# Column tiles of 32 for every TensorE operation of a pair-weighted averaging kernel

## The diff under test

Each operation with a 128-column stationary operand is given as four with 32 columns, at output partitions 0, 32, 64 and 96: gate, projection, turning and output product. The columns that stream through stay 384, 256, 128 and 64. The order of the work, its waits and its results stay. For each of the four the high and low parts run outside, the four tiles inside, as in the averages.

```diff
--- before.py
+++ after.py
@@ -1016,9 +1016,12 @@
                     if s % 2 == 0 and a == 0:
                         wait(pe, xt_sb, it, R, s // 2 + 1)
                     wait(pe, g_sb, it, 2 * PERIOD, 2 * s + a)
-                    half = slice(D + a * P, D + (a + 1) * P)
-                    mm(ps_g[:, 0:N], wvg_hi[:, half], xt[:, s % PERIOD, :], start=True, stop=False)
-                    mm(ps_g[:, 0:N], wvg_lo[:, half], xt[:, s % PERIOD, :], start=False, stop=True).then_inc(g_pe, 1)
+                    for l, w in enumerate((wvg_hi, wvg_lo)):
+                        for j in range(4):
+                            cols = slice(D + a * P + 32 * j, D + a * P + 32 * j + 32)
+                            last = mm(ps_g[32 * j:32 * j + 32, 0:N], w[:, cols], xt[:, s % PERIOD, :],
+                                      start=l == 0, stop=l == 1)
+                    last.then_inc(g_pe, 1)
 
                 def project(q, i):
                     if i == 0:
@@ -1027,10 +1030,11 @@
                         wait(pe, vl_sb, it, 24, 3 * q + i // 2)
                     for half in range(2):
                         u = 2 * i + half
-                        x_t = xt[:, 2 * (q % R) + u // T, u % T * P:(u % T + 1) * P]
-                        o = ps_vx[i % 2][:, half * D:(half + 1) * D]
-                        mm(o, x_t, wvg_hi[:, 0:D], start=True, stop=False)
-                        last = mm(o, x_t, wvg_lo[:, 0:D], start=False, stop=True)
+                        for l, w in enumerate((wvg_hi, wvg_lo)):
+                            for j in range(4):
+                                keys = slice(u % T * P + 32 * j, u % T * P + 32 * j + 32)
+                                last = mm(ps_vx[i % 2][32 * j:32 * j + 32, half * D:(half + 1) * D],
+                                          xt[:, 2 * (q % R) + u // T, keys], w[:, 0:D], start=l == 0, stop=l == 1)
                     last.then_inc(v_pe, 1)
 
                 def turn_x(q):
@@ -1039,8 +1043,10 @@
                         wait(pe, xlo_done, it, 2, m + 1)
                     wait(pe, vl_sb, it, 24, 3 * q - 1)
                     for u in range(2 * T):
-                        last = nc.tensor.transpose(ps_xt[:, u * P:(u + 1) * P],
-                                                   xs[:, m % 2, 2 * (q % 4) + u // T, u % T, :], ident_h[:, :])
+                        for j in range(4):
+                            last = nc.tensor.transpose(ps_xt[32 * j:32 * j + 32, u * P:(u + 1) * P],
+                                                       xs[:, m % 2, 2 * (q % 4) + u // T, u % T, 32 * j:32 * j + 32],
+                                                       ident_h[:, :])
                     last.then_inc(x_pe, 1)
 
                 def output():
@@ -1049,12 +1055,13 @@
                     if s % 2 == 0:
                         wait(pe, fin_sb, it, R, s // 2)
                     for t in range(T):
-                        o = ps_p[:, (s % 2 * T + t) * C:(s % 2 * T + t + 1) * C]
+                        cols = slice((s % 2 * T + t) * C, (s % 2 * T + t + 1) * C)
                         for a in range(2):
-                            g_hi, g_lo = (gt[:, s % 2, l, a, t * P:(t + 1) * P] for l in range(2))
-                            mm(o, g_hi, wo_hi[:, a, :], start=a == 0, stop=False)
-                            mm(o, g_hi, wo_lo[:, a, :], start=False, stop=False)
-                            last = mm(o, g_lo, wo_hi[:, a, :], start=False, stop=a == 1)
+                            for n, (l, w) in enumerate(((0, wo_hi), (0, wo_lo), (1, wo_hi))):
+                                for j in range(4):
+                                    rows = slice(t * P + 32 * j, t * P + 32 * j + 32)
+                                    last = mm(ps_p[32 * j:32 * j + 32, cols], gt[:, s % 2, l, a, rows], w[:, a, :],
+                                              start=a == 0 and n == 0, stop=a == 1 and n == 2)
                     last.then_inc(p_pe, 1)
 
                 if exists(it, c, 0):
```

## The program it belongs to

```python
# x: (1, 512, 384, 64) f32; z: (1, 384, 384, 128); H = 8 heads, C = 32, H * C = 256
m = group_norm(x, 32 groups over all rows)
zn = layer_norm(z);  logits = einsum('bqkz,zh->bhqk', zn, w_z) + b_z + mask
w = softmax(logits)                                  # 8 x 384 x 384
mn = layer_norm(m)
v = (mn @ w_v + b_v).reshape(B, S, N, H, C)          # S = 512 rows, N = 384
o = einsum('bhqk,bskhc->bsqhc', w, v)                # the averages
g = sigmoid(mn @ w_g + b_g)                          # the gate
out = x + (o * g).reshape(B, S, N, 256) @ w_o + b_o  # the output product
```

## Where the time went without the edit

| | before |
|---|---|
| median of 3 runs | 3210.35 us (3209.58 to 3211.82) |
| the profiled execution, its time | 3211.53 us |
| its span in the profile | 3209.7 us |
| PE busy | 2998.8 us (93%) |
| PE weight load busy | 1975.0 us (62%), 54842 loads |
| DVE, ACT, POOL busy | 68%, 59%, 54% |
| PE's share of the chain that ended last | 89% |
| chain, averages (L1007) | 48% |
| chain, gate (L1020, L1021), projection (L1032, L1033) | 12%, 10% |
| chain, turning of x (L1042), output product (L1055 to L1057) | 4%, 9% |

### Profiler output for the unedited kernel

How to read it: one execution, slowest core, us unless ns; L and a number is a source line. 1 busy time by engine, 2 the same in 40 slices (tenths; PEclk the granted TensorE clock), 3 DMA queues, 4 the chain that set the end, 5 groups by cost and what they waited for, 6 DMA issues and landing times.

```text
span 3209.7 us, 129097 instructions
## 1 busy us (share of the span) xinstructions
PE 2998.8 (93%) x54842; PEld 1975.0 (62%) x54842; DVE 2194.8 (68%) x3477; ACT 1908.8 (59%) x3120; POOL 1730.3 (54%) x624
## 2 busy tenths in 40 slices
PE   6776738999999999999999999999999999999998
PEld 4554525666666666666666666666666666666665
DVE  6988975666666666666666666666666666666665
ACT  4555535666666666666666666666666666666664
POOL 4666655555555555555555555555555555555530
PEclk9888858999999999999999999999999999999999
DMA  7876811111222221211222221121122222121111
GB/s 319 355 286 280 343 47 41 55 55 55 62 61 62 61 61 52 62 52 53 61 61 61 61 61 55 59 61 52 52 61 62 61 61 61 52 61 52 52 42 42
DMA packets 213479, 285.30 MB, mean 89 GB/s; under 512 B 5366, under 2 KB 202104, under 8 KB 202248
## 3 DMA queue, kind: packets, MB, share of 16 engines
q1 hardware_dynamic: 211776, 276.84, 25.2%
q0 software_dynamic: 192, 0.59, 0.1%
q10 hardware_dynamic: 1032, 0.21, 0.0%
HBM read 227.29 MB, written 50.33 MB: 86 GB/s over the span
## 4 chain that ended last, share of the span: by engine, by line
PE 89%; DVE 5%; issue 2%; POOL 2%; ACT 1%; DMA 1%; DVEq 0%; ACTq 0%; POOLq 0%; SPq 0%
PE pair L1007 48%; PE pair L1020 7%; PE pair L1032 5%; PE pair L1033 5%; PE pair L1021 5%; PE pair L1042 4%; PE pair L958 4%; PE pair L1055 3%; PE pair L1057 3%; PE pair L1056 3%; DVE reg_a L813 2%; PE pair L972 1%; DVE reg_o L784 1%; PE pair L965 1%; DVE reg_g L749 0%
## 5 line engine op out<-in xcount | busy, mean ns | idle before, releaser
L1007 PE MATMUL pair<-wth,reg_v 128*32 128x384 f16 x24576 | 1597.8, 327 | 2.1 <-issue 2.1
L602 ACT ACTIVATE reg_g<-pair,wback 128x384 f32<-128x384 f32 x1024 | 598.2, 584 | 991.5 <-PE pair L1021 991.4
L1007 PE MATMUL pair<-reg_w,reg_v 128*32 128x384 f16 x12288 | 1047.7, 326 | 9.8 <-issue 9.6
L881 DVE SCALAR_TENSOR_TENSOR pair<-pair,reg_g 128x768 f32<-128x768 f32 x512 | 494.9, 967 | 719.1 <-PE pair L1007 719.1
L1007 PEld LDWEIGHTS pair<-wth,reg_v 128*32 128x32 f16 x24576 | 661.6, 97 | 392.9 <-issue 59.6
L899 DVE TENSOR_TENSOR reg_g<-pair,reg_g 128x768 f16<-128x768 f32 x512 | 489.2, 955 | 195.3 <-ACT reg_g L626 195.3
L491 POOL TENSOR_TENSOR reg_x<-reg_x 128x1512 f16<-128x1512 f32 x64 | 196.6, 3072 | 685.1 <-ACT reg_x L579 685.1
L875 DVE TENSOR_TENSOR reg_v<-pair,reg_v 128x512 f16<-128x512 f32 x768 | 522.0, 680 | 12.4 <-ACT reg_v L610 12.4
L610 ACT ACTIVATE reg_v<-pair 128x512 f16<-128x512 f32 x768 | 458.4, 597 | 9.0 <-PE pair L1033 8.9
L626 ACT ACTIVATE reg_g<-pair 128x768 f16<-128x768 f32 x512 | 415.3, 811 | 53.0 <-DVE pair L881 11.2
L1007 PEld LDWEIGHTS pair<-reg_w,reg_v 128*32 128x32 f16 x12288 | 335.0, 97 | 161.3 <-issue 20.9
(11 more groups left out here) (136 smaller groups left out, 4073.9 us busy)
## 6 DMA issues: line engine op xcount, KB each, us to landing
reg_v<-in_x SPq DMA_DIRECT2D x12, 4096.0 KB, 12.1
reg_x<-in_x SPq DMA_DIRECT2D x64, 768.0 KB, 4.8
reg_o<-in_x SPq DMA_DIRECT2D x64, 768.0 KB, 4.8
out<-reg_o SPq DMA_DIRECT2D x64, 768.0 KB, 4.1
reg_x<-in_L_conv_z SPq DMA_DIRECT2D x36, 1024.0 KB, 10.9
reg_z<-in_L_conv_z SPq DMA_DIRECT2D x36, 1024.0 KB, 11.7
mk<-in_L_conv_mask POOLq DMA_DIRECT2D x3, 192.0 KB, 3.1
reg_w<-in_L_conv_w_v ACTq DMA_DIRECT2D x1, 64.0 KB
```

The lines of the kernel that those rows point to most:

```text
L602: act.activation(gate[:, s % 2, a, :], ps_g[:, 0:N], ACT.Sigmoid, scale=wback[:, 1:2]).then_inc(g_sb, 1)
L881: dve.scalar_tensor_tensor(ps_o[c % 2], ps_o[c % 2], 1.0 / W_SCALE, gate[:, c % 2, :, :], ALU.mult, ALU.mult).then_inc(gated_sb, 1)
L1007: last = mm(ps_o[c % 2][32 * j:32 * j + 32, a, :], v[:, b, T * s + k, h * HC:(h + 1) * HC], w[:, k, h, :], start=k == 0 and n == 0, stop=k ...
```

## Forecast, written ahead of the run

TensorE was taken to bound the loop, at about 5.25 us a step; 256 x (0.22 + 0.10) = 82 us saved, less 13 us for added instructions, left some 70: 3140 us, 8 times in 10 between 3115 and 3300.

## On the chip

Run time went up by 20.5%.

The changed kernel takes 3866.93 us (median of four runs, 3865.34 to 3882.3) against 3211.09 us for the kernel before beside it: a ratio of 1.2052, 95% interval 1.2021 to 1.2084. It is 656 us slower.

The account below looks back on a forecast made before the run.

Parts of the forecast that it names:

- changes of tile shape cost 0.11 us each at the averages, and go: Entering and leaving full width around the averages costs TensorE 0.11 us each; removing both saves 0.22 us in odd steps.
- what is gained before the turning becomes a longer wait for VectorE: In even steps turning x waits for VectorE's subtraction, so only the switch back, about 0.10 us, is saved.
- the sum had 0.32: Switch savings per odd and even step together, 0.22 + 0.10 us, taken 256 times: 82 us.
- the output product issues 72 pairs about as fast as 18: Output product's 72 tiled pairs fit the 0.54 us that its 18 pairs have now, one pair each 7.5 ns.
- the sum had 0.17: Saving in a step without turning: 0.22 us of switches, with 0.05 us allowed for slower issue.
- the added instructions cost 0.05 us in each odd step: Slower issue costs 0.05 us per odd step, 13 us in all; even steps hide some 0.3 us in the wait.
- The strongest rival named: Output product at 20 ns a pair takes 1.44 us: 302 us lost, 3512 us; slower by over 0.2% had chance 0.30.

## Looking back

### Why the prediction was wrong

The main cause, outright: the change gives TensorE 102458 pairs of weight load and matmul where it had 54842, and its program arrives in blocks of 256 instructions, no closer than 4.0 us on the mean. A step of the changed kernel uses 392 of them, which without a stop take about 5.1 us: a block in 3.3 us. So the engine runs dry, mostly after one to three blocks, and in the loop it waits 439.9 us for "issue" (for nothing that the profile shows) where before it waited 11.7 us. That it is the number of instructions and not the tiles was shown by two runs. The kernel before with nothing newly tiled, but its averages cut into pieces until it had 103994 pairs, took 3815.1 us; the pieces by themselves, without a stop, cost 0.06 us a step. The changed kernel with its output product alone put back to full width, 74810 pairs and all the rest in tiles, took 3188.09 us, 22 us under the kernel before.

Point by point:

- Forecast: changes of tile shape cost 0.11 us each at the averages, and go. Right. In an undisturbed step the averages take 2.92 us and not 3.04, and the gate's first half 0.33 and not 0.43. The Trainium skill, page "TensorEngine Tiling (Array Packing)", section "Key Properties", says that a change of tiling mode drains the engine; the trace agrees, with 0.11 us.
- Forecast: in even steps, those that turn x, what is gained before the turning becomes a longer wait for VectorE, and 0.10 us are kept. Right as far as it was tested: with all but the output product in tiles, where only even steps could gain, two steps took 10.389 us against 10.493. With the output product cut down in both, tiles took 0.303 us less for two steps, where the sum had 0.32.
- Forecast: the output product issues 72 pairs about as fast as 18, 0.05 us allowed in a step without turning. The size was off within the product too: 0.60 us in place of 0.54, and 0.05 us more at the gate behind it (0.69 us with a switch of shape, where the product alone was in tiles), 8.3 to 9.6 ns a pair. So a step without turning and without a stop saved 0.09 us (5.10 against 5.19) where the sum had 0.17.
- Forecast: the added instructions cost 0.05 us in each odd step (one without the turning of x) and nothing in even ones (with it), 13 us in all. The rate at which they can be given was weighed within the output product alone, and even steps were to hide a slower one. This is the step that failed: with them a step took 1.28 us longer than before on the mean (656 us over 512 steps). The product is a short burst, and does well as one: 768 instructions often run between two stops, seldom more; what can't be kept up is the refilling over the whole step. One number of the kernel before pointed at it: its 456 instruction transfers over 3209.7 us, which had to grow to 838. It could not price it, as the trace of before doesn't show the floor; 4.0 us was seen only once the program was denser.
- The strongest rival named (the output product at 20 ns a pair, 3512 us) had the right side and the wrong place. The product took at most 9.6 ns a pair where nothing stopped it; the stops fall on averages, projections, turnings, gates and the product alike.
- Not forecast at all: the turn of the loop. Of 575 us of stops over 0.6 us (from one start on TensorE to the next), 448 us lie inside the trips of the loop and 127 us right behind its branch, at two stops a trip; before, all such stops together were 13.9 us. Why they are longer there was not tested, and the length doesn't go by the number of instructions alone: with most of the output product left out, stops there were longer than before, with 47162 pairs and with 71738.
- The clock was not forecast either: behind the long stops TensorE runs at 1.2 GHz; the mean clocks, 0.933 of 3863.5 us and 0.968 of 3209.7 us, make (0.067 x 2 x 3863.5) - (0.032 x 2 x 3209.7) = 312 us more at that level. Work that lasts 312 us there lasts 156 us at the higher one, so 156 us is the most that it can cost; part of it is no loss, as instructions arrive meanwhile. Idle "issue" time (428 us more) and at most 156 us for the clock, less some 80 us saved in switches, come to 504 us of the 656 us; the waits booked on VectorE at the loop's turn (33.4 + 27.9 us) add 61. The rest was not split.

The Trainium skill, page "Runtime: NRT & Kernel Launch", section "Instruction fetch mechanics", says that an engine's instruction memory is a FIFO refilled in 16 KiB blocks of 256 instructions, and that crossing a block is mostly hidden. The block size agrees with the stops at multiples of 256. That it is hidden holds for the kernel before, with transfers 6.05 us apart, and not for the changed kernel, with 4.08 us and 439.9 us of waits.

### What to carry to other kernels

Where a change multiplies an engine's instructions, divide its loads and matmuls by the time of the stretch and compare with the supply: here nothing stopped steadily at 284 in a 5.2 us step (18 ns each, all in tiles but the output product); at 314 in 5.4 us 18 stops of over 0.6 us fell inside the 29 trips of the loop and a longer one at each turn; 392 took 6.5 us (656 us more over 512 steps, 1.28 us each on 5.25). Take tiles for the operations with many streamed columns, where one instruction holds the engine long, and leave the ones with few (64 here) at full width, even at the price of two switches of 0.11 us: that form was the only one here that beat the kernel before. And before taking work out of a stretch, see which wait it was covering.

### What the hardware showed that was not expected

- A transfer of instructions takes about 1.1 us, and all of them together 1.5% of the DMA engines' time, yet they are no closer than 4.0 us on the mean; in the changed kernel the median distance was 3.82 us where no data packet fell between two of them and 4.61 us where over 300 did (a longer distance also takes in more packets). What sets the floor stayed open.
- Taking five sixths of the output product out of the kernel before made it 21.5 us slower: stops at the turn of the loop, mostly 0.5 to 1 us before, grew to about 2 us. What sets their length stayed open.
- Four column tiles issue 72 pairs in 0.60 us, 8.3 ns a pair or 4.2 ns an instruction, as long as the instructions are there; over a long time an instruction costs 15.2 ns.
